# Backward half of a graph layer: target rows by a plain load and a product, scatter-additions in pairs

## The chip, the cores and the metric
The kernel runs on one core of a Trainium2 chip. The core has five engines with a queue of their own each: TensorE (PE in the profile, PEld for its weight loads), VectorE (DVE), ScalarE (ACT), GpSimd (POOL) and SyncE (SP), and 16 DMA engines that they share. Each engine works through its queue in order and waits at semaphores. The metric is the device time of one launch, in microseconds.

## The reference
`x` has 100000 nodes of 128 channels; 25000 edges go from `src` to `dst`, and `dst` is sorted. Four layers follow one another, each on `h = relu(layernorm(x))`. The one that matters here is the third (layer 2 counted from 0):
```python
def _mean_aggregate(feat, src, dst, num_nodes):
    summed = jax.ops.segment_sum(feat[src], dst, num_segments=num_nodes)
    deg = jax.ops.segment_sum(jnp.ones((src.shape[0],), feat.dtype), dst, num_segments=num_nodes)
    return summed / jnp.maximum(deg, 1.0)[:, None]
...
fwd_neigh = _mean_aggregate(feat, src, dst, n)
bwd_neigh = _mean_aggregate(feat, dst, src, n)
h = jnp.concatenate((h_self, fwd_neigh, bwd_neigh), axis=1)
rst = h @ W.T
```
The backward mean adds up, for each source node, the rows of its targets. The weights are multiplied in first, so what is gathered and added are rows of `h @ W_fwd` and `h @ W_bwd`.

## The kernel before
Nodes without an edge need no neighbours and go through all four layers as plain dense blocks ("ticks") that are spread over the whole program as filler. Nodes with edges live in compact tables of "slots": 25000 for targets (D) and 25000 for sources (S). Edges come in 200 tiles of P = 125, eight tiles (J = 8) to an iteration, so every stage has 25 iterations. The stages are A and B (layer 0), C (layer 1 and the projections of the second layer), D (neighbour sums of layer 2), E (end of layer 2, start of layer 3) and F (sums of layer 3). Between stages all engines meet.

Stage D is the one that the change touches. In iteration i it does this with edges:
- POOL gathers eight tiles of forward rows into `fu` (`sources`, from `fwd2`) and eight tiles of target rows into `bv` (`targets`, from `bwd2`). Both go through the helper at L716, so the trace names them by their tiles.
- PE makes the carry over tile ends (L814), the sums of runs of equal targets (L846) with the equality matrices `runs.S`, which an earlier stage stored in `eq_rows` and SP loads again, and in `backs` (L1895) the product of `Q` (which edges of a tile have the same source, made by DVE) and `bv`.
- ACT takes the products out of PSUM: L855 the runs, L1870 (`keep_back`) the backward sums, into `bs`, in three groups of 2, 3 and 3 tiles.
- POOL adds `bs` to `back_sums` in HBM by scatter-addition, one tile at a time (L1794). A row that is met twice within a tile goes to a pad row; rows may repeat between tiles, so each addition waits until the one before has landed.
- DVE divides and adds (L1846 to L1852), and SP moves rows.

Beside this two ticks run per iteration: eight units of statistics (DVE L466 on), `norm` (ACT L519), transposes (PE L537), copies out of PSUM (ACT L551), products (PE L566, L569), and ends (DVE L668 to L680).

The order on each queue is not found at run time. `pipeline` sorts the steps of an engine by the table `places`: the whole part of a number says how many loop passes late a step runs, the fraction where in the pass it stands. The functions `keep_back` and `add_back` are tied by `s_freed`: POOL counts it up as it passes the wait before an addition, and ACT may overwrite a group of `bs` only after that. `tail=3` runs the last passes outside the loop.

Of the kernel before, what the change touches and what calls it, by code (L numbers as in the profile page):

```python
# [25 lines left out]
i32 = mybir.dt.int32  # L26
ALU = mybir.AluOpType
# [3 lines left out]
P = 125  # L31
J = 8
B = P * J
C = 128
# [80 lines left out]
def gnn_program(nc, x, src_pt, dst_pt, run_last, run_last_before, run_end_before, dst_next_pt, src_row, dst_row, dst_prev_row,  # L115
# [23 lines left out]
    back = dram("back_sums", [2 * E + P, CW])  # L139
# [87 lines left out]
    pads = keep("pads", [P, J])  # L227
# [5 lines left out]
    with ExitStack() as ctx:  # L233
# [54 lines left out]
        def _(pool):  # L288
# [10 lines left out]
            GP.iota(pads[:, :], [[0, J]], base=2 * E, channel_multiplier=1,  # L299
# [459 lines left out]
    class Runs:  # L759
# [5 lines left out]
        def __init__(self, ctx, tag, V, width, s_row, carry_bank, banks, drow=None, stored=None):  # L765
# [8 lines left out]
            self.S, self.ends = t("S", [P + 1, J, P]), t("ends", [P, J * R])  # L774
# [11 lines left out]
        def load(self, sp, i):  # L786
            wait_sp(sp, self.s_sum, START + i * self.n)
            split_load(sp, self.S.rearrange("p j q -> p (j q)"), eq_rows[bass.ds(i * (P + 1), P + 1), :], self.s_row)

        def store(self, sp, i):  # L790
            wait_sp(sp, self.s_eq, START + i + 1)
            split_load(sp, eq_rows[bass.ds(i * (P + 1), P + 1), :], self.S.rearrange("p j q -> p (j q)"), self.stored)
# [6 lines left out]
        def equalities(self, v, i):  # L799
# [5 lines left out]
            DV.tensor_tensor(self.S[:, :, :], by_tile(self.drow),  # L805
# [28 lines left out]
        def sums(self, *gs):  # L834
            def do(pe, i):
# [4 lines left out]
                for g in gs:  # L840
# [3 lines left out]
                    for j in self.groups[g]:  # L844
                        to = self.bank(g)[:, j - self.groups[g][0], :]
                        ins = PE_.matmul(to, self.S[:, j, :], self.V[:, j, :], start=True, stop=True)  # L846
# [20 lines left out]
    with ExitStack() as ctx:  # L867
# [41 lines left out]
        s_eqst = sem_of(ctx, "A_equalities_stored")  # L909
        runs = Runs(ctx, "A", V_all, 2 * C, s_dr, c_bank[:, 0:2 * C], [t_bank], drow=drow, stored=s_eqst)  # L910
# [59 lines left out]
        def _(sp):  # L970
            share = back.rearrange("(p r) c -> p (r c)", p=P)
# [53 lines left out]
            sp.wait_ge(s_eqst, START + 32 * EIT)  # L1025
            sp.wait_ge(s_zero, START + 32 * (CLEAR // J * EIT + bool(NBACK % EIT)))
# [697 lines left out]
    with ExitStack() as ctx:  # L1724
# [7 lines left out]
        bs, Q = tile("bs", [P, J, CW]), tile("Q", [P, J, P])  # L1732
        srow = tile("srow", [P, B], i32)
# [3 lines left out]
        from8, to8 = tile("from8", [P, J], i32), tile("to8", [P, J], i32)  # L1737
# [4 lines left out]
        s_from, s_to, s_ix = sem("sources_copied"), sem("targets_copied"), sem("index_copied")  # L1742
        s_freed = sem("adds_passed")
        s_fu, s_bv, s_add = (dma_sem(ctx, "D_" + n) for n in ("src_rows", "dst_rows", "back_added"))
        s_dr, s_sr, s_sl, s_eq = sem("dst_row"), sem("src_row"), sem("self_loaded"), sem("equalities_ready")
        s_B, s_Bs = sem("back_in_psum"), sem("back_kept")
        runs = Runs(ctx, "D", fu_all, CW, s_dr, b_bank[0][:, 2 * CW:3 * CW], [t_bank])
# [406 lines left out]
```

## Time and profile before
| | |
|---|---|
| median of 3 runs | 6333.89 us (6332.55 to 6367.4) |
| profiled execution | 6339.26 us |
| its span | 6337.5 us |
| busy, share of the span | PE 67%, DVE 63%, ACT 59%, POOL 58% |
| stage D, 3612 to 5082 us | PE 1083.8, ACT 923.5, POOL 937.8, DVE 825.8 us busy |
| granted TensorE clock | 0.787 over the span |

A share of the span is a mean over stages that have different limits. What the change does must be read inside stage D, iteration by iteration.

### The profile page before, as it was taken

Reading aid. Unit: us, or ns where it says so; the run is one execution under the profiler, and the core shown is the slowest. Engines: PE = TensorE matmul, PEld = TensorE weight load, DVE = VectorE, ACT = ScalarE, POOL = GpSimd, SP = SyncE. Lnnn points to the kernel's source line nnn. Section 1 sums busy time; section 2 is a strip of 40 time slices with the busy share of each in tenths; the row PEclk is TensorE's granted clock in tenths of the full one; section 3 lists DMA queues with packets and bytes.
Section 4 is the critical chain, followed back from the end, with each engine's and each line's share of the span. In section 5 each row is a group of like instructions: output and inputs, shape, how many; then the busy total and the mean of one; then the engine's idle time right before and its main releaser. Section 6 shows DMA issues by size and latency. Waiting matters only on the chain. (4 is left out here: it accounts for less than half of the span.)

```text
span 6337.5 us, 108751 instructions
## 1 busy us (share of the span) xinstructions
PE 4260.4 (67%) x25379; PEld 3500.3 (55%) x25379; DVE 4019.9 (63%) x12689; ACT 3738.7 (59%) x8956; POOL 3668.9 (58%) x3078
## 2 busy tenths in 40 slices
PE   2677667678888875777777687777777567742222
PEld 2555555557777764666666565656666456632121
DVE  5777777667777756888888665555556467731111
ACT  2777676678888864666666576666666445520000
POOL 4666666223555007777777366666666535457777
PEclk9888888889999986777777788877888777765555
DMA  3666666345677542444444344443444389952222
GB/s 99 189 181 189 180 191 177 108 119 155 152 165 165 165 143 71 107 112 107 113 108 106 99 102 105 104 100 86 104 105 105 67 213 236 232 130 75 76 76 68
DMA packets 699857, 821.44 MB, mean 130 GB/s; under 512 B 226054, under 2 KB 537926, under 8 KB 699795
## 3 DMA queue, kind: packets, MB, share of 16 engines
q1 hardware_dynamic: 452659, 694.51, 39.4%
q0 software_dynamic: 246848, 126.27, 11.4%
q14 instruction: 45, 0.37, 0.0%
q8 instruction: 17, 0.28, 0.0%
q10 hardware_dynamic: 288, 0.01, 0.0%
HBM read 450.57 MB, written 371.66 MB: 130 GB/s over the span
## 5 line engine op out<-in xcount | busy, mean ns | idle before, releaser
L1794 POOL DMA_INDIRECT back_sums<-D_bs,D_idx x200 | 415.2, 2076 | 339.1 <-DMA back_sums<-D_bs,D_idx 237.3
L519 ACT ACTIVATE D_h<-xl,D_off,D_sm 125x128 f32<-125x128 f32 x1200 | 476.9, 484 | 11.5 <-DVE D_off L504 11.2
L721 POOL DMA_INDIRECT slot_of<-B_slot,B_lead x250 | 310.3, 1241 | 219.2 <-issue 120.0
L814 PE MATMUL F_carry<-F_pu,F_run_ends 125*9 125x129 f32 x400 | 88.4, 414 | 435.3 <-DMA F_pu<-proj,F_from 435.3
L537 PE MATMUL D_tp<-ident,D_h 125*128 125x125 f32 x1600 | 266.4, 303 | 168.7 <-ACT D_h L519 168.7
L721 POOL DMA_INDIRECT out<-E_x4S,E_put x200 | 258.0, 1290 | 201.2 <-issue 115.8
L2078 DVE TENSOR_SCALAR F_rc<-F_run_total 125x8 f32<-125x8 f32 x25 | 5.2, 209 | 572.9 <-ACT F_run_total L855 572.9
L531 PE MATMUL A_gram<-A_h 125*128 125x129 f32 x1600 | 262.8, 330 | 146.2 <-ACT A_h L519 145.7
L551 ACT ACTIVATE D_hT<-D_tp 128x500 f32<-128x500 f32 x400 | 222.6, 580 | 226.8 <-PE D_tp L537 221.5
L716 POOL DMA_INDIRECT C_pv<-proj,C_sd x200 | 305.9, 1530 | 76.5 <-issue 76.5
L716 POOL DMA_INDIRECT C_ss<-slot_of,C_src x200 | 302.6, 1513 | 76.5 <-issue 53.4
L531 PEld LDWEIGHTS A_gram<-A_h 125*128 125x128 f32 x1600 | 245.8, 239 | 171.3 <-ACT A_h L519 157.7
L716 POOL DMA_INDIRECT C_pu<-proj,C_pu x200 | 255.5, 1277 | 128.2 <-DVE C_run_kept L1630 72.8
L519 ACT ACTIVATE A_h<-A_xg,A_shift,A_scale 125x128 f32<-125x128 f32 x800 | 318.0, 481 | 18.1 <-DVE A_shift L504 18.0
L820 ACT ACTIVATE F_run_kept<-F_carry 9x129 f32<-9x129 f32 x25 | 6.7, 268 | 528.4 <-PE F_carry L815 528.4
L716 POOL DMA_INDIRECT A_xv<-x,A_dst x200 | 269.2, 1346 | 84.4 <-issue 81.0
L537 PEld LDWEIGHTS D_tp<-ident,D_h 125*128 125x128 f32 x1600 | 199.5, 156 | 212.1 <-ACT D_h L519 178.6
L180 POOL DMA_DIRECT2D scratch<-slot_v x14 | 8.0, 572 | 532.2 <-POOLq L190 503.3
L814 PEld LDWEIGHTS F_carry<-F_pu,F_run_ends 125*9 125x9 f32 x400 | 51.3, 133 | 467.9 <-issue 441.7
L716 POOL DMA_INDIRECT A_xu<-x,A_src x200 | 256.0, 1280 | 85.3 <-issue 82.4
L716 POOL DMA_INDIRECT D_bv<-bwd,D_to x200 | 257.6, 1288 | 80.9 <-issue 79.9
L716 POOL DMA_INDIRECT F_pu<-proj,F_from x200 | 258.2, 1291 | 77.6 <-issue 53.3
(460 smaller groups left out, 15022.6 us busy)
## 6 DMA issues: line engine op xcount, KB each, us to landing
A_xg<-x SPq DMA_DIRECT2D x100, 448.0 KB
back_sums<-A_zero SPq DMA_DIRECT2D x50, 451.5 KB
D_x<-x SPq DMA_DIRECT2D x50, 448.0 KB
out<-D_final SPq DMA_DIRECT2D x50, 448.0 KB
A_drow<-dst_row SPq DMA_DIRECT2D x25, 492.2 KB
A_srow<-src_row SPq DMA_DIRECT2D x25, 488.3 KB
D_srow<-src_row SPq DMA_DIRECT2D x25, 488.3 KB
E_backD<-back_sums SPq DMA_DIRECT2D x25, 451.5 KB
```

The source lines that it names most:

```text
L180: pool.dma_start(scratch[0:1, :], slot_v[0:1, 0:1]).then_inc(sem, 16)
L519: ins = AC.activation(h[:, j, 0:C], self.u[k].x[:, j, :], ACT.Relu, scale=scale[:, j:j + 1], bias=shift[:, j:j + 1])
L531: ins = PE_.matmul(self.gram_bank[:, 0:CW], h[:, j, 0:C], h[:, j, :], start=False, stop=False)
L537: ins = PE_.transpose(self.tp[half][:, j * P:(j + 1) * P], h[:, half * HALF + j, 0:C], ident[0:P, 0:P])
L551: AC.activation(hT[:, half * HALF * P:(half + 1) * HALF * P], self.tp[half][:, 0:HALF * P], ACT.Copy).then_inc(self.s_hT, 1)
L716: return GP.indirect_dma_start(out=to, out_offset=None, in_=table, in_offset=bass.IndirectOffsetOnAxis(ap=index, axis=0))
L721: return GP.indirect_dma_start(out=table, out_offset=bass.IndirectOffsetOnAxis(ap=index, axis=0), in_=of, in_offset=None, bounds_check=lim ...
L814: PE_.matmul(out_, self.ends[:, j * R:(j + 1) * R], self.V[0:P, j, :], start=j == 0, stop=False)
L820: AC.activation(self.kept[:, :], self.carry_bank[0:R, :], ACT.Copy).then_inc(self.s_kept, 1)
L1794: GP.indirect_dma_start(out=back[:, :], in_=bs[:, n, :], in_offset=None, compute_op=ALU.add, out_offset=bass.IndirectOffsetOnAxis(ap=idx8[ ...
L2078: step(DV.tensor_scalar(rc8[:, :], runs.total[:, :, C], 1.0, None, ALU.max))
```

## The change
In stage D the eight gathers of target rows are gone. Edges are sorted by target, and the slot of a target is the place of the last edge of its run, so a tile's target rows, but for the run that goes on past its end, lie in the tile's own stretch of `bwd2`. That stretch is loaded by a plain strided DMA as `Dt` (127 rows by 8 tiles), DVE sets to zero the rows that don't end a run (`mask`), and a product with `runs.S`, loaded with one more row for the tile's last run, writes the target rows to PSUM (`targets` on PE). ACT copies them to `bv` (`keep_targets`). The row of the run that holds a tile's last edge comes from two gathers of 100 rows at the start of D, stored to `run_rows` and loaded one line an iteration. To have their indices in the right layout, stage A stores and reloads `last_slots`.

The scatter-additions now go in pairs. So that two tiles in flight never hit the same row, an edge of the even tile whose source is also in the odd tile is sent to a pad (`hit`, `idx`), and the product for the odd tile takes its share as well (`QX`). The pads are twice as many, POOL waits once per pair, and `places` and the waits on `s_freed` are new on all engines.

```diff
-    back = dram("back_sums", [2 * E + P, CW])
+    back = dram("back_sums", [2 * E + 2 * P, CW])
+    last_slot_row = dram("last_slot_row", [1, T], i32)
+    run_rows = dram("run_rows", [EIT, J * CW])
...
+            sp.dma_start(last_slot_row[:, :], slot_d[P - 1:P, :]).then_inc(s_last, 16)
...
+            sp.wait_ge(s_last, START + 16)
+            for h in range(2):
+                sp.dma_start(last_slots[:, h:h + 1], last_slot_row[:, h * (T // 2):(h + 1) * (T // 2)]
+                             .rearrange("o (k u) -> (o k) u", u=1)).then_inc(s_last, 16)
...
-            def targets(p):
+            for h in range(2):
+                gather(r_all[:, h, 0:C], bwd2[:, :], last_slots[:, h:h + 1]).then_inc(s_rg, 16)
+
+            def add_back(m):
                 def do(pool, i):
-                    if p == 0:
-                        pool.wait_ge(s_bv, FIRST + i * (16 * J))
-                        GP.tensor_copy(to8[:, :], slot_d[:, bass.ds(i * J, J)]).then_inc(s_to, 1)
-                        wait_sw(pool, s_to, START + i + 1)
-                        wait_sw(pool, s_B, START + i * len(GROUPS))
-                    for j in (2 * p, 2 * p + 1):
-                        gather(bv[:, j, 0:C], bwd2[:, :], to8[:, j:j + 1]).then_inc(s_bv, 16)
-                return do
...
-                    wait_sw(pool, s_Bs, i * len(GROUPS) + ((n + 1) // 3 + 1 + START))
-                    pool.wait_ge(s_add, i * (16 * J) + (16 * n + FIRST))
+                    wait_sw(pool, s_Bs, i * len(GROUPS) + ((2 * m + 2) // 3 + 1 + START))
+                    pool.wait_ge(s_add, i * (16 * J) + (32 * m + FIRST))
                     pool.sem_inc(s_freed, 1)
-                    GP.indirect_dma_start(out=back[:, :], in_=bs[:, n, :], in_offset=None, compute_op=ALU.add,
-                                          out_offset=bass.IndirectOffsetOnAxis(ap=idx8[:, n:n + 1], axis=0)).then_inc(s_add, 16)
+                    for n in (2 * m, 2 * m + 1):
+                        GP.indirect_dma_start(out=back[:, :], in_=bs[:, n, :], in_offset=None, compute_op=ALU.add,
+                                              out_offset=bass.IndirectOffsetOnAxis(ap=idx8[:, n:n + 1], axis=0))\
+                            .then_inc(s_add, 16)
...
+            pipeline(pool, 4, [(p, 0, sources(p)) for p in range(4)] + [(4 + m, 1, add_back(m)) for m in range(J // 2)],
+                     places=(0.19, 0.31, 0.44, 0.69, 1.81, 1.94, 2.06, 2.56))
...
+            def load_rows(sp, i):
+                wait_sp(sp, s_bvm, START + i * len(GROUPS))
+                runs.load(sp, i)
+                sp.dma_start(runs.S[P + 1:P + 2].rearrange("p j q -> p (j q)"),
+                             eq_rows[bass.ds(i * (P + 1) + P - 1, 1), :]).then_inc(s_lr, 16)
+
+            def load_targets(sp, i):
+                wait_sp(sp, s_bvm, START + i * len(GROUPS))
+                split_load(sp, Dt[0:P, :, 0:C], rows(bwd2, i), s_Dt)
+                sp.dma_start(Dt[P + 1:P + 2].rearrange("p j c -> p (j c)"), run_rows[bass.ds(i, 1), :]).then_inc(s_Dt, 16)
...
+            sp.wait_ge(s_rr, START + 16)
...
+                for m in range(J // 2):
+                    DV.scalar_tensor_tensor(out=QX[:, m, :], in0=srow[:, (2 * m + 1) * P:(2 * m + 2) * P],
+                                            scalar=s8[:, 2 * m:2 * m + 1], in1=ones_q[:, :], op0=ALU.is_equal, op1=ALU.mult,
+                                            accum_out=hit[:, m:m + 1])
...
+            def mask(v, i):
+                step = ch["mask"].start(v, i)
+                step(DV.tensor_copy(l8[:, :], lead_open[:, bass.ds(i * J, J)]))
+                v.wait_ge(s_Dt, START + i * 48 + 48)
+                DV.tensor_copy(Dt[0:P, :, C], l8[:, :])
+                DV.tensor_tensor(Dt[0:P, :, 0:C], Dt[0:P, :, 0:C], l8[:, :].unsqueeze(2).to_broadcast([P, J, C]),
+                                 ALU.mult).then_inc(s_masked, 1)
...
+            def keep_targets(a, i):
+                a.wait_ge(s_B, START + i * len(GROUPS))
+                for n, g in enumerate(GROUPS):
+                    a.wait_ge(s_bvm, START + i * len(GROUPS) + n + 1)
+                    AC.activation(bv[:, g[0]:g[-1] + 1, :],
+                                  b_bank[n][0:P, 0:len(g) * CW].rearrange("p (j c) -> p j c", c=CW), ACT.Copy).then_inc(s_bv, 1)
...
+            a.wait_ge(s_rg, FIRST + 32)
+            a.dma_start(run_rows.rearrange("i (j c) -> (i j) c", c=CW).rearrange("(h k) c -> k h c", h=2), r_all[:, :, :])\
+                .then_inc(s_rr, 16)
...
+            def targets(pe, i):
+                pe.wait_ge(s_masked, START + i + 1)
+                pe.wait_ge(s_dr, START + i * 32 + 32)
+                pe.wait_ge(s_lr, START + i * 16 + 16)
+                pe.wait_ge(s_Bs, START + i * len(GROUPS))
...
+                        to = b_bank[n][0:P, at:at + CW]
+                        if j % 2:
+                            PE_.matmul(to, QX[:, j // 2, :], bv[:, j - 1, :], start=True, stop=False)
+                        ins = PE_.matmul(to, Q[:, j, :], bv[:, j, :], start=j % 2 == 0, stop=True)
```

On POOL, in the loop of stage D, this stood around the start of an iteration's additions (D_bv are the gathered target rows, D_fu the forward rows, D_idx the copy of the indices):
```order
L716 DMA D_bv<-bwd,D_to 125x128 x2
L1788 ISA
L1789 ISA
L1789 COPY D_idx<-D_idx 125x8
L707 REGISTER_ALU
L707 ISA
L1794 DMA back_sums<-D_bs,D_idx 50125x129
L716 DMA D_fu<-fwd,D_from 125x128 x2
L1792 REGISTER_ALU
L1794 DMA back_sums<-D_bs,D_idx 50125x129
```
There every addition was followed by two gathers. Now the same place reads so:
```order
L719 DMA D_fu<-fwd,D_from 125x128 x6
L1802 REGISTER_ALU
L1805 DMA back_sums<-D_bs,D_idx 50250x129 x2
L719 DMA D_fu<-fwd,D_from 125x128 x2
L1797 ISA
L710 REGISTER_ALU
L1799 ISA
L1799 COPY D_idx<-D_idx 125x8
L710 ISA
L1805 DMA back_sums<-D_bs,D_idx 50250x129 x2
```
The last pair of an iteration has six gathers ahead of it and two behind it; behind the first pair (the last row) comes the second, and then at the head of the loop the third, with no gather between them.

On PE the sums and the backward product stood like this (D_T are the sums of runs, D_tp the transposes of a tick, D_B the banks of the backward sums):
```order
L846 MATMUL D_T<-D_fu,D_run_S 125x129 x2
L566 MATMUL D_mm<-bias_bn,ones 125x512
L569 MATMUL D_mm<-W_bn,D_hT 125x128 x4
L566 MATMUL D_mm<-bias_bn,ones 125x512
L569 MATMUL D_mm<-W_bn,D_hT 125x128 x4
L528 REGISTER_ALU
L537 MATMUL D_tp<-ident,D_h 128x125 x4
L528 REGISTER_ALU
L537 MATMUL D_tp<-ident,D_h 128x125 x4
L1895 MATMUL D_B<-D_bv,D_Q 125x129 x8
```
and the end of the loop now reads
```order
L849 MATMUL D_T<-D_fu,D_run_S 125x129 x3
L1947 REGISTER_ALU
L1952 MATMUL D_B<-D_Dt,D_run_S 125x129 x8
L572 MATMUL D_mm<-W_self,D_hT 125x128 x8
L418 REGISTER_ALU
L418 COMPARE_AND_BRANCH
```
The product that makes the target rows (L1952) is new and stands behind the sums of the same iteration; the backward product itself comes half a pass later, in the next pass of the loop.

## Rows read from the trace of the kernel before

**Rows 1.** Busy time by stage: stretch, length, busy (count) of PE, PEld, DVE, ACT, POOL, clock, DMA.
```profile
1215.00:2110.00 895.00, 727.85 (x4950) 611.99 (x4951) 662.24 (x2217) 731.61 (x1789) 335.71 (x352) 0.91 0.59 144
3612.00:5082.00 1470.00, 1083.77 (x6350) 866.65 (x6350) 825.81 (x2858) 923.46 (x2325) 937.76 (x679) 0.79 0.42 96
```
**Rows 2.** POOL's first copy of each iteration of D, and the third of them.
```profile
L1767 POOL COPY D_from<-slot_s x25: 190/965/1570, 3624.1 to 4954.2; 125x8 int32 x22, 125x8 int32<-125x8 int32 x3
...
3699.71 1.57 POOL L1767 COPY D_from<-slot_s 125x8 int32<-125x8 int32 x1
```
**Rows 3.** Busy time, columns as in 1: ten iterations of stage D, then stage B.
```profile
4042.00:4610.00 568.00, 434.14 (x2544) 347.24 (x2544) 331.97 (x1153) 373.40 (x941) 377.58 (x273) 0.80 0.44 101
1300.00:2050.00 750.00, 618.24 (x4267) 523.34 (x4268) 572.81 (x1902) 626.39 (x1531) 323.73 (x340) 0.92 0.66 158
```
**Rows 4.** Groups by line, POOL, the same ten iterations.
```profile
L1794 POOL DMA_INDIRECT back_sums<-D_bs,D_idx x81 | 168.3, 2078 | 127.0 <-DMA back_sums<-D_bs,D_idx 82.8 <-issue 38.0 <-ACT D_bs L1870 6.1
```
**Rows 5.** Timeline of POOL in stage D: start, duration, instruction, idle before.
```profile
4246.41 0.20 POOL L1789 COPY D_idx<-D_idx 125x8 int32 x1
4247.85 2.03 POOL L1794 DMA_INDIRECT back_sums<-D_bs,D_idx  x1 [1.23 <-ACT D_bs L1870]
4250.18 1.24 POOL L716 DMA_INDIRECT D_fu<-fwd,D_from  x1 [0.30 <-issue]
4251.72 1.21 POOL L716 DMA_INDIRECT D_fu<-fwd,D_from  x1 [0.31 <-issue]
4253.73 2.01 POOL L1794 DMA_INDIRECT back_sums<-D_bs,D_idx  x1 [0.80 <-issue]
...
4267.36 2.01 POOL L1794 DMA_INDIRECT back_sums<-D_bs,D_idx  x1 [1.93 <-DMA back_sums<-D_bs,D_idx]
...
4277.55 2.01 POOL L1794 DMA_INDIRECT back_sums<-D_bs,D_idx  x1 [5.11 <-DMA back_sums<-D_bs,D_idx]
...
4280.93 1.24 POOL L716 DMA_INDIRECT D_fu<-fwd,D_from  x1 [1.17 <-issue]
```
**Rows 6.** Timeline of POOL at the end of stage D, first and last of eight additions.
```profile
5031.14 2.00 POOL L1794 DMA_INDIRECT back_sums<-D_bs,D_idx  x1 [1.11 <-ACT D_bs L1870]
...
5072.34 1.98 POOL L1794 DMA_INDIRECT back_sums<-D_bs,D_idx  x1 [3.90 <-DMA back_sums<-D_bs,D_idx]
```
**Rows 7.** Waits in the ten iterations: total, times, longest.
```profile
PE D_tp L537 <- ACT D_h L519: 60.5, 66, 2.6
...
PE D_B L1895 <- DMA D_bv<-bwd,D_to: 49.4, 5, 10.5
...
ACT D_bs L1870 <- POOLq L1793: 23.6, 5, 5.7
```
**Rows 8.** Busy time, columns as in 1, two short stretches of one iteration.
```profile
4258.00:4268.00 10.00, 8.66 (x63) 7.18 (x63) 9.44 (x28) 8.57 (x23) 6.64 (x5) 1.00 0.58 145
4278.00:4290.00 12.00, 11.90 (x48) 10.34 (x49) 1.75 (x4) 2.60 (x7) 8.67 (x8) 0.50 0.35 73
```
**Rows 9.** Timeline of PE, columns as in 5.
```profile
4224.18 2.01 PE L569 MATMUL D_mm<-W_self,D_hT 128*125 128x128 f32 x16 [0.25 <-ACT D_hT L551]
...
4278.10 3.81 PE L1895 MATMUL D_B<-D_bv,D_Q 125*125 125x129 f32 x16 [9.42 <-DMA D_bv<-bwd,D_to]
```
**Rows 10.** Groups and lines with the shapes that the change adds (third: stage A, min/median/max ns).
```profile
L1870 ACT ACTIVATE D_bs<-D_B 125x387 f32<-125x387 f32 x20 | 9.0, 476 | 23.6 <-POOLq L1793 23.6
L1848 DVE TENSOR_TENSOR D_meanb<-D_run_total,D_rc 125x1024 f32<-125x1024 f32 x10 | 12.2, 1224 | 0.3
L1047 DVE SCALAR_TENSOR_TENSOR A_junk<-A_srow,A_s,A_upper x200: 335/345/408, 62.1 to 1109.7; 125x125 f32<-125x125 int32 x100
```
**Rows 11.** DMA issues: name, queue, count, us from issue to landing.
```profile
D_fu<-fwd,D_from POOLq DMA_INDIRECT x80, 3.4
```
**Rows 12.** Timeline of ACT and of PE at the start of stage D.
```profile
3617.32 3.19 ACT L519 ACTIVATE D_h<-xl,D_off,D_sm 125x128 f32<-125x128 f32 x8 [0.47 <-DVE D_off L504]
...
3643.58 3.61 PE L814 MATMUL D_B<-D_fu,D_run_ends 125*9 125x129 f32 x16 [7.41 <-DMA D_fu<-fwd,D_from]
```

More of the change, by code:

```diff
@@ L759, in gnn_program, with __init__ @@
     class Runs:
-        def __init__(self, ctx, tag, V, width, s_row, carry_bank, banks, drow=None, stored=None):
+        def __init__(self, ctx, tag, V, width, s_row, carry_bank, banks, drow=None, stored=None, rows=P + 1):
             self.stored = stored
@@ L773, in __init__ @@
             s = lambda n: sem_of(ctx, f"{tag}_run_{n}")
-            self.S, self.ends = t("S", [P + 1, J, P]), t("ends", [P, J * R])
+            self.S, self.ends = t("S", [rows, J, P]), t("ends", [P, J * R])
             self.on, self.kept, self.total = t("on", [R, R]), t("kept", [R, width]), t("total", [P, J, width])
@@ L1753, in gnn_program @@
         pl = st.plan
-        ch = {n: Chain(sem("step_" + n), c) for n, c in (("source", 1), ("finish", 3))}
+        ch = {n: Chain(sem("step_" + n), c) for n, c in (("source", 3), ("finish", 3), ("mask", 1))}
         start_semaphores()
@@ L1853, in _ @@
             pipeline(v, st.period, st.vector({**ticks[0].ends(), **ticks[1].ends()})
-                     + [runs.take_rows, same_source, finish], tail=3,
-                     places=(1.3, 1.22, 1.58, 1.42, 1.34, 1.62, 1.5, 1.46, 1.78, 1.54, 1.98, 1.9, 1.66, 2.1,
-                             1.94, 1.82, 2.14, 2.06, 2.02, 2.26, 2.18, 2.38, 0.86, 1.74, 2.7))
+                     + [runs.take_rows, same_source, finish, mask], tail=3,
+                     places=(1.4, 1.33, 1.67, 1.52, 1.44, 1.71, 1.63, 1.56, 1.87, 1.79, 1.98, 1.9, 1.83, 2.1,
+                             2.02, 1.94, 2.25, 2.17, 2.06, 2.37, 2.29, 2.48, 0.75, 1.6, 2.21, 1.13))
         @block.scalar
@@ L1886, in carry @@
                 runs.carry(pe, i)
+            def targets(pe, i):
[3 more added lines that the diff above has]
+                pe.wait_ge(s_Bs, START + i * len(GROUPS))
+                for n, g in enumerate(GROUPS):
+                    for j in g:
+                        at = (j - g[0]) * CW
+                        ins = PE_.matmul(b_bank[n][0:P, at:at + CW], runs.S[:, j, :], Dt[:, j, :], start=True, stop=True)
+                    ins.then_inc(s_bvm, 1)
             def backs(pe, i):
-                pe.wait_ge(s_bv, FIRST + i * (16 * J) + 16 * J)
+                pe.wait_ge(s_bv, START + i * len(GROUPS) + len(GROUPS))
                 pe.wait_ge(s_eq, START + i + 1)
```

78 lines of the change are left out of this document (47 added, 31 removed).

## The prediction
> **What bounds the kernel now.** The change is almost all in stage D, so I read the busy times by stage first: D takes 1470 us, 23% of the span, and no engine there is busy for more than 74% of it [rows 1]. POOL starts an iteration every 57.0 us once the pipeline is full: from the third start, 3699.7, to the 25th, 4954.2, there are 22 periods [rows 2]. In ten iterations from 4042 to 4610 the period is 56.8 us, with 43.4 us of PE, 37.3 of ACT, 33.2 of DVE and 37.8 of POOL in each [rows 3].
>
> POOL is busy for 37.8 us but never free. Behind an addition come two gathers, and the next addition starts 5.88 us after the one before, 0.80 us after the second gather's end [rows 5]. At the stage's end, with no gathers between, eight additions still start 5.9 us apart (41.2 us over seven intervals): 2.0 us on POOL and 3.9 us until the sum has landed [rows 6]. So eight serial additions cost 8 x 5.9 = 47.2 us whether or not gathers fill the gaps; 1.4 us for the copy of the indices (4246.41 to 4247.85) and about 0.5 for the other copies make 49.1 us. The other 7.7 us are late landings, such as the 10.2 us from 4267.36 to 4277.55 [rows 5]; the wait for landings is 8.3 us an iteration in all [rows 4].
>
> Who waits for POOL shows in the waits: PE 4.9 us an iteration for gathered target rows, up to 10.5 at once, and ACT 2.4 us for the buffer that the next addition frees [rows 7]. After such a wait TensorE's clock is at 0.50 (1.2 GHz), as from 4278 to 4290 behind 9.42 us of idleness; from 4258 to 4268 it is 1.00 (2.4 GHz) [rows 8, 9]. So POOL's chain sets the period, and its stalls also make PE slower.
>
> **POOL's part.** Eight gathers and one copy go. With two additions back to back a pair takes 2.0 + 0.3 (the gap between POOL's DMAs) + 5.9 = 8.2 us until it has landed, if the second lands as one alone does. First to second and second to third pair: 8.2 each. Behind the third come the copy and six gathers: 2.3 to the second addition, 3.4 to the first gather (4277.55 to 4280.93), five more by 1.54, 2.0 to the next pair: 15.4, which covers a landing even if it is late. Behind the fourth come two gathers, which are hidden, and the index copy, which waits for the landing: 8.2 + 1.4 = 9.6. Sum 41.4 us [rows 5, 6]. Of the 7.7 us of late landings three of eight waits are still exposed: 2.9 us, or all of it if it strikes just those. POOL needs **44.3 to 49.1 us**.
>
> **The engines' parts.** PE gets 12 matmuls, which the trace counts as two records each. Sixteen records take 2.01 us at the high clock and 3.81 us at the low one [rows 9], so 24 cost 3.0 or 5.7 us. ACT gets three copies, 0.48 us for three tiles: 1.3 us, to 38.7. DVE gets one product of 125x1024 (1.22 us), four of 125x125 with an accumulator (0.35 us and a short read each) and small ones, about 3.5 us, to 36.7 [rows 10]. SP gets one more load of 500 KB and two single rows; DMA is 44% busy, and eight gathers of as many bytes go. I cost that at nothing: each has about a sixth of a pass ahead of its reader in the order, some 8 us. If Dt were late, DVE would stand at `mask` with a tick's ends behind it.
>
> For PE the clock decides. At a mean of 0.80, 60% of the time is at the high clock, where the work goes 1/0.53 times as fast, so 43.4 us are 43.4 x (0.6 + 0.4 x 0.53) = 35.2 us of work at the high clock, and 38.2 with the addition. Its idle time is 13.4 us; 4.9 go with the gathers, and 8.5 stay (6.0 of them short waits for ACT's `norm`) [rows 3, 7]. If the clock stays at 0.80, the period is 43.4 + about 4 + 8.5 = 55.9 us; if it is 1.00 throughout, 38.2 + 8.5 = 46.7. In stage B, where no POOL chain stops PE and PE and ACT are busy for 82% and 84%, the clock is 0.92 [rows 3]; at that, 38.2 / 0.925 + 8.5 = **49.8 us**. I take this, since B is the nearest row: the same units, densely fed. ACT at B's share would need 38.7 / 0.835 = 46.3 us, less than PE. So POOL (at most 49.1) gives up the bound to PE.
>
> The clock has a rule in the Trainium skill too. By "TensorE: Matmul & The Clock Gate" (Part 1) the throttled state is the default and sustained activity releases it, so removing POOL's stalls should give the high clock back; the trace agrees (0.50 behind the wait of 9.42 us, 1.00 in the dense stretch). Taken to its end the rule gives 46.7 us; without it the period would be 55.9.
>
> **The edges.** At the start of D the last rows must be gathered (two gathers, 3.1 us, landing 3.4 us [rows 11]) before ACT leaves its first wait, and ACT's store must land before SP loads anything. ACT's first `norm`, now at 3617.3, starts when POOL's semaphores are primed (3624.1) and the rows are in, about 3631: 14 us later. PE stood still for 7.4 us at 3643.6 for the forward rows [rows 2, 12], which takes up some of it: 7 to 14, I take +10. At the end the last eight additions take 3 x 8.2 + 2.3 = 26.9 instead of 41.2 us: -14. The second period, still short, shrinks by about 4. Three small DMAs at the end of stage A: up to 3, taken whole.
>
> **Sum.** 22 x (57.0 - 49.8) = 158, + 14 + 4 - 10 - 3 = 163 us less. The profiled execution took 6339.3 (span 6337.5, 1.8 around it), so 6176; it lies 5.4 above the median of the runs, which leaves **6170 us**, 2.6% faster.
>
> **The rivals.**
> - *The clock stays high throughout* (the rule taken to its end): period 46.8, POOL still within its range and ACT at 46.3. 22 x 10.2 + 5 = 229: 6105 us. For it: short gaps like 0.25 us leave the clock at 1.00. Against: B has those gaps only and is at 0.92. Chance 17%.
> - *Pairs don't overlap*: the second landing comes as late as one behind the other, a pair costs 11.8, and POOL's three exposed waits bring 41.4 + 3 x 3.6 + 2 = about 53.5. 22 x 3.5 + 5 = 82: 6252 us. For it: late landings of 10 us exist already. Against: gathers 1.54 us apart overlap without waiting. 15%.
> - *The new DVE work holds POOL up.* POOL's copy of indices took 0.97 us in the median at one place and 0.20 at another [rows 2, 5], while additions average 2.08 us against 1.98 with DVE idle [rows 4, 6]; with the upper POOL bound and all of some 2.8 us of new two-input work on top, the period is 51.9, 22 x 5.1 + 5 = 117: 6217 us. 5%. This is what the Trainium skill says in "SBUF — State Buffer" (SBUF: two separate sides): VectorE with two inputs in SBUF and a GpSimd instruction that reads SBUF exclude each other. The long copies agree with it, the additions hardly show it.
> - *Slower: PE gets a new wait in place of the old.* L1952 waits for mask, for two loads and for all three `keep_back`, the last of which waits for POOL's first pair. If PE stands there as long as it stood at L1895 (4.9 us) and the clock therefore stays at 0.80: 55.9 + 4.9 = 60.8 us, 22 x 3.8 = 84 more, less the 5: 6413 us. It decides from 1.1 us of such waiting on. For it: the same banks are filled twice a pass. Against: in the order a third of a pass lies between kept and needed. 8%.
> - *Nothing on PE improves*: the old wait goes, the clock stays: 55.9, 22 x 1.1 + 5 = 29: 6305 us. 5%.
>
> My forecast has the remaining 50%; its own range is 6125 to 6215. The range of 8 in 10 takes in the high clock, the non-overlapping pairs and DVE's hold: **6045 to 6295**. One per cent, about what a measurement can tell from no change, is 63 us. Faster by more: 50 + 17 + 5 and most of the 15, 0.80. Within: 0.12. Slower: 0.08.
>
> **What would show it.** A period of POOL's starts near 50 us; additions in pairs 2.3 us apart, and 8.2 us from pair to pair at the end of the stage; the granted clock in stage D above 0.88; no wait of PE over 3 us at L1965. It would be wrong if PE waited at L1952, if ACT's waits for POOL at `keep_back` grew, or if pairs stood 11 us or more apart at the stage's end.

## The result and the profile after

The changed kernel takes **6077.01 us** (median of 4 runs, 6074.31 to 6086.83) against 6337.88 us (6332.55 to 6367.4) for the kernel before, run beside it: a ratio of **0.9581, 95% interval 0.9554 to 0.9608**, so 4.2% less. The forecast was 6170, the range 6045 to 6295. The profiled execution took 6086.8 us (span 6085.1), 252.4 less than the profiled execution before.

In the changed kernel the copy of the indices of the source rows, with which POOL starts an iteration of D, is L1784, the scatter-addition L1805, the product with the stored equalities L1952, and the product that the old one at L1895 became L1965. POOL's copies (min/median/max ns, first and last start), as in [rows 2]:

```profile
L1784 POOL COPY D_from<-slot_s x25: 189/981/2076, 3626.5 to 4723.3; 125x8 int32 x23, 125x8 int32<-125x8 int32 x2
```

The third starts at 3702.03, so 22 periods take 1021.3 us: **46.4 us each**, where it was 57.0. Busy times of the whole stage and of ten iterations, columns as in [rows 1, 3]:

```profile
3614.00:4838.00 1224.00, 968.40 (x6950) 783.78 (x6950) 895.86 (x3234) 942.42 (x2403) 698.90 (x457) 0.92 0.56 119
3800.00:4260.00 460.00, 387.08 (x2776) 313.20 (x2776) 353.13 (x1279) 375.69 (x958) 277.77 (x181) 0.94 0.58 123
```

The clock went from 0.80 to 0.94. PE is now busy for 84% of a period and ACT for 82%, close to their shares in stage B (82% and 84%, from [rows 3]); POOL is busy for 60%. The group of POOL's additions in these ten iterations, as in [rows 4], and the waits, as in [rows 7]:

```profile
L1805 POOL DMA_INDIRECT back_sums<-D_bs,D_idx x81 | 165.6, 2044 | 136.9 <-DMA back_sums<-D_bs,D_idx 99.3 <-issue 25.3 <-ACT D_bs L1922 12.2
```
```profile
POOL back_sums L1805 <- DMA back_sums<-D_bs,D_idx: 99.3, 20, 8.5
...
PE D_B L817 <- DMA D_fu<-fwd,D_from: 42.4, 8, 7.9
...
ACT D_bs L1922 <- POOLq L1803: 21.0, 8, 4.7
...
POOL D_idx L1799 <- DMA back_sums<-D_bs,D_idx: 8.8, 5, 4.2
PE D_B L1965 <- ACT D_bv L1913: 7.4, 10, 0.8
PE D_tp L540 <- ACT D_h L522: 6.1, 29, 0.2
```

Three things are to be seen. POOL waits 9.9 us a period for additions to land ahead of the next one, and 0.9 more ahead of the copy of the indices: more than before (8.3 of a longer period). The only wait put down to another engine are the 1.2 us between that copy and the first pair. The rest of its idle time has no releaser in the profile: gaps of 0.3 to 1.2 us between its own instructions and a few longer ones, up to 5.3 us. PE's wait for gathered target rows is gone, but it waits 4.2 us a period for forward rows, again gathered by POOL, where it hardly did before. And PE's many short waits for ACT's `norm`, 6.0 us a period before [rows 7], are down to 0.6. One iteration on POOL, columns as in [rows 5]:

```profile
4175.90 2.18 POOL L719 DMA_INDIRECT D_fu<-fwd,D_from  x1 [0.31 <-issue]
4178.38 2.43 POOL L1805 DMA_INDIRECT back_sums<-D_bs,D_idx  x1 [0.30 <-issue]
4185.91 2.01 POOL L1805 DMA_INDIRECT back_sums<-D_bs,D_idx  x1 [5.10 <-issue]
4188.22 1.26 POOL L719 DMA_INDIRECT D_fu<-fwd,D_from  x1 [0.30 <-issue]
4189.79 1.25 POOL L719 DMA_INDIRECT D_fu<-fwd,D_from  x1 [0.30 <-issue]
4191.37 0.19 POOL L1799 COPY D_idx<-D_idx 125x8 int32 x1 [0.33 <-DMA back_sums<-D_bs,D_idx]
4192.78 2.03 POOL L1805 DMA_INDIRECT back_sums<-D_bs,D_idx  x1 [1.22 <-ACT D_bs L1922]
4195.11 2.01 POOL L1805 DMA_INDIRECT back_sums<-D_bs,D_idx  x1 [0.30 <-issue]
4200.89 1.98 POOL L1805 DMA_INDIRECT back_sums<-D_bs,D_idx  x1 [3.76 <-DMA back_sums<-D_bs,D_idx]
4203.17 1.97 POOL L1805 DMA_INDIRECT back_sums<-D_bs,D_idx  x1 [0.30 <-issue]
4211.85 1.98 POOL L1805 DMA_INDIRECT back_sums<-D_bs,D_idx  x1 [6.71 <-DMA back_sums<-D_bs,D_idx]
4214.13 1.97 POOL L1805 DMA_INDIRECT back_sums<-D_bs,D_idx  x1 [0.30 <-issue]
4215.33 0.97 POOL L1784 COPY D_from<-slot_s 125x8 int32 x1
```

The first pair behind the copy of the indices goes out 2.33 us apart and the next pair follows after 8.1. The one after that comes only 10.96 us later: while its predecessor was landing, SP issued a burst of eleven DMAs (first and last):

```profile
4203.95 0.36 SPq L110 DMA_DIRECT2D out<-D_final  x1
...
4210.56 0.33 SPq L112 DMA_DIRECT2D self_D<-D_sumb  x1
```

At the end of the stage, where there are no bursts and no gathers, first and last of four pairs, as in [rows 6]:

```profile
4785.94 2.00 POOL L1805 DMA_INDIRECT back_sums<-D_bs,D_idx  x1 [1.11 <-ACT D_bs L1922]
4788.25 1.98 POOL L1805 DMA_INDIRECT back_sums<-D_bs,D_idx  x1 [0.31 <-issue]
4794.08 1.98 POOL L1805 DMA_INDIRECT back_sums<-D_bs,D_idx  x1 [3.85 <-DMA back_sums<-D_bs,D_idx]
...
4812.52 1.98 POOL L1805 DMA_INDIRECT back_sums<-D_bs,D_idx  x1 [0.30 <-issue]
```

Two additions in flight have both landed 5.8 us after the second one's start. One alone takes as long [rows 6], so the second lands no later for having the first ahead of it.

Over the eleven iterations from 3800 to 4330 the third pair's delay goes with SP's activity. Where SP issued at most six DMAs since the second pair's start, the third pair came 5.9 to 6.0 us behind the second addition (three iterations); with eight, 7.5 and 7.6; with ten or eleven, 8.5 to 10.5 (six iterations). That is a correlation, and no run took the bursts away.

**Where the 252.4 us of the span went.** From D's first start on POOL to its first copy: 11.1 to 8.7 us, -2.4. The first two periods together: 75.6 and 75.5, nothing (the first fell from 26.1 to 19.3 us, the second grew from 49.5 to 56.2). Twenty-two periods: -233.2. From the 25th start to the end of D: 126.9 to 97.7, -29.2. Against that D starts 4.8 us later, and what follows D is 7.7 us longer in this execution. Stage A accounts for the later start: a row near its end (L1216, now L1226, memset of `N_col` on DVE) moved from 1206.2 to 1214.8.

### The profile page after: what moved, and what is told of

The parts are those of the page before. It is cut to its first block and busy times, and to the rows that moved or that the text cites. A ratio compares the mean times of both kernels' runs of the same rounds, so it can differ in the third digit from the quotient of the medians.

```text
span 6085.1 us, 110402 instructions
## 1 busy us (share of the span) xinstructions
PE 4141.0 (68%) x25979; PEld 3412.8 (56%) x25979; DVE 4078.8 (67%) x13043; ACT 3758.5 (62%) x9031; POOL 3441.1 (57%) x2855
## 5 line engine op out<-in xcount | busy, mean ns | idle before, releaser
L1805 POOL DMA_INDIRECT back_sums<-D_bs,D_idx x200 | 409.1, 2045 | 348.0 <-DMA back_sums<-D_bs,D_idx 260.5
L817 PE MATMUL F_carry<-F_pu,F_run_ends 125*9 125x129 f32 x400 | 89.1, 416 | 431.2 <-DMA F_pu<-proj,F_from 431.2
L719 POOL DMA_INDIRECT D_fu<-fwd,D_from x200 | 270.8, 1354 | 112.2 <-issue 84.0
L817 PEld LDWEIGHTS F_carry<-F_pu,F_run_ends 125*9 125x9 f32 x400 | 51.3, 133 | 464.4 <-issue 438.1
L724 POOL DMA_INDIRECT out<-F_outb,F_lead x200 | 239.8, 1199 | 82.9 <-issue 82.9
L724 POOL DMA_INDIRECT slot_of<-A_slot,A_once x150 | 191.5, 1276 | 164.3 <-DMA slot_of<-A_slot,A_once 125.8
L540 PE MATMUL B_tp<-ident,B_h 125*128 125x125 f32 x1400 | 196.0, 281 | 110.3 <-ACT B_hT L554 86.6
```

The costliest lines, as they stand in the source:

```text
L540: ins = PE_.transpose(self.tp[half][:, j * P:(j + 1) * P], h[:, half * HALF + j, 0:C], ident[0:P, 0:P])
L719: return GP.indirect_dma_start(out=to, out_offset=None, in_=table, in_offset=bass.IndirectOffsetOnAxis(ap=index, axis=0))
L724: return GP.indirect_dma_start(out=table, out_offset=bass.IndirectOffsetOnAxis(ap=index, axis=0), in_=of, in_offset=None, bounds_check=lim ...
L817: PE_.matmul(out_, self.ends[:, j * R:(j + 1) * R], self.V[0:P, j, :], start=j == 0, stop=False)
L1805: GP.indirect_dma_start(out=back[:, :], in_=bs[:, n, :], in_offset=None, compute_op=ALU.add, out_offset=bass.IndirectOffsetOnAxis(ap=idx8[ ...
```

## The experiments

Two theories stood against each other. **The chain theory**: POOL's chain of additions and gathers still sets the period. It would be 41.4 us by the prediction's own sum, plus 5.0 of late landings. **The engine theory**: PE (and beside it ACT), at stage B's busy share and clock, is the bound, as predicted. A variant of the first says that a loop runs over PE, ACT and POOL, in which the carry's product and the forward rows gathered for it hold everything. Where an expectation has a letter for a theory, it says itself what that theory is; I use the words above. "Period" is always from the 3rd to the 25th start of POOL's iteration.

**E1. Loaded target rows, but one addition at a time.**

```diff
 for n in (2 * m, 2 * m + 1):
+    if n % 2:
+        wait_sw(pool, s_add, i * (16 * J) + (16 * n + FIRST))
     GP.indirect_dma_start(out=back...
```


> The changed kernel, but the second addition of a pair waits until the first has landed, as before the change; everything else, the order included, stays. Theory A (POOL's chain of additions and the forward gathers in it set the period, 46.4 us in the changed kernel): a pair takes 2 x 5.9 = 11.8 instead of 8.2 us, four pairs 14.4 us more, less what was idle anyway: period 57 to 61 us, 6330 to 6430 us. Theory B (PE at its higher clock sets the period, and POOL has slack): POOL was idle for some 18 us of 46, so most of the 14.4 us is absorbed: under 50 us, under 6170 us.

Measured: 6466.62 us (6459.35 to 6477.35), ratio 1.0202 [1.018, 1.0225], period 61.3 us. That is above even the chain theory's 57 to 61 us and 6330 to 6430, and far from the engine theory's 50. The kernel is **slower than the one before**, by 4.3 us a period. POOL's timeline shows why:

```profile
4174.49 2.03 POOL L1807 DMA_INDIRECT back_sums<-D_bs,D_idx  x1 [0.30 <-issue]
4180.39 2.00 POOL L1807 DMA_INDIRECT back_sums<-D_bs,D_idx  x1 [3.87 <-DMA back_sums<-D_bs,D_idx]
...
4218.28 2.58 POOL L1807 DMA_INDIRECT back_sums<-D_bs,D_idx  x1 [3.90 <-DMA back_sums<-D_bs,D_idx]
4220.06 0.99 POOL L1784 COPY D_from<-slot_s 125x8 int32 x1
4222.21 1.26 POOL L719 DMA_INDIRECT D_fu<-fwd,D_from  x1 [1.15 <-issue]
```

Eight additions cost 5.9 us each as before. But in the new order six forward gathers stand in one gap: from 4218.28 to 4222.21 are 3.9 us, and six gathers up to the next addition take another 9.9 (4164.62 to 4174.49 one iteration earlier). That is 13.8 us in place of 5.9. The prediction's 49.1 us for the serial chain plus these 7.9 make 57.0; the other 4.3 us are for the most part late landings. In this order, taking eight gathers off POOL gains nothing by itself, since they lay in gaps that the serial additions leave anyway. Compared with the changed kernel, pairing is worth 14.9 us a period, which is more than the 4 x 3.6 = 14.4 us of four landings hidden.

**E2 and E2b. Pairs, but target rows gathered.** Two of the eight target gathers come behind each pair. The product L1952, the mask and the copies are gone. E2b moves the last two gathers ahead of the fourth pair.

```diff
+    for j in (2 * p, 2 * p + 1):
+        gather(bv[:, j, 0:C], bwd2[:, :], to8[:, j:j + 1]).then_inc(s_bg, 16)
...
-                     places=(0.19, 0.31, 0.44, 0.69, 1.81, 1.94, 2.06, 2.56))
+                     places=(0.19, 0.31, 0.44, 0.69, 1.81, 1.94, 2.06, 2.56, 0.85, 0.97, 1.1, 1.58))   # E2
+                     places=(0.19, 0.31, 0.44, 0.69, 1.81, 1.94, 2.06, 2.56, 0.85, 0.97, 1.1, 1.5))    # E2b
```


> The changed kernel with target rows gathered again (eight gathers an iteration, two behind each pair; no load of Dt, no mask, no product for them, no copies to bv); the pairs stay. Theory A: the gathers fill the gaps behind the first three pairs, and POOL's chain is 9.2 + 8.2 + 19.4 + 12.6 = 49.4 us, with late landings 50 to 53: some 6190 us (6160 to 6250), so the pairs give most of the gain. Theory C (the load and the product give most of it, since PE's wait for gathered rows is what mattered): 54 us or more, 6270 us or more.

> The run with gathered target rows and pairs again, with the last two target gathers ahead of the fourth pair instead of behind it. In that run PE waited 15.9 us an iteration for gathered rows. If the place of the last two gathers is what held it up (a ring: last gather, product, copy, four pairs, last gather), the ring loses a pair's 4.6 us and more: period 51 to 54 us, 6200 to 6290 us. If gathering into one buffer costs this in any order, because the gathers can start only behind the product and the pairs must follow it: 56 us or more, 6320 us or more.

Measured: E2 6364.27 us (6361.83 to 6373.85), ratio 1.0043 [1.0028, 1.0058], period 57.8; E2b 6292.78 (6289.54 to 6302.34), ratio 0.9928 [0.9904, 0.9953], period 54.8. Waits of E2 in ten iterations (3900 to 4476):

```profile
PE D_B L1976 <- DMA D_bv<-bwd,D_to: 159.2, 10, 16.6
...
POOL back_sums L1817 <- issue: 123.3, 78, 7.1
```

E2 is far above the chain theory's 6160 to 6250 us and within the 6270 or more of the rival named in its expectation; E2b is just above its better case (6200 to 6290). Neither settles that question, as the waits show. PE stands for 16 us a period waiting for target rows that POOL fetches too late. In E2b it is 95.7 us in seven waits, 13.7 each. POOL's own instructions are not what fills the period: sixteen gathers at 1.54, eight additions at 2.3 and the copies, about 2.4, make 45.5 us, an estimate from [rows 5], and the period is 57.8. POOL hardly waits for landings any more, but it stands idle for 12.3 us a period ahead of additions, for which the profile names no releaser. ACT's copies into `bs` (L1933) and the first additions of the two pairs that need them show what it is:

```profile
4037.49 0.39 ACT L1933 ACTIVATE D_bs<-D_B 125x258 f32<-125x258 f32 x1 [13.75 <-PE D_B L1976]
4038.94 2.02 POOL L1817 DMA_INDIRECT back_sums<-D_bs,D_idx  x1 [3.29 <-issue]
...
4052.28 0.85 ACT L1933 ACTIVATE D_bs<-D_B 125x387 f32<-125x387 f32 x2
...
4054.21 2.02 POOL L1817 DMA_INDIRECT back_sums<-D_bs,D_idx  x1 [6.86 <-issue]
```

In all ten iterations the first pair starts 1.06 us behind the end of ACT's first copy and the second pair 1.07 or 1.08 us behind the end of its later copies. Those two places on ACT were taken over from the changed kernel and lie 14.5 to 15.0 us apart. In E2b the second pair stands 1.07 or 1.08 us behind ACT's copies in all ten iterations from 3900 as well. So what holds these two kernels is a ring over POOL's gathers, PE's product, ACT's copies and POOL's pairs, in an order that was not made for them. They are no price of pairing alone, and whether a fitting order with gathered rows would come nearer to 46 us was not tried. The four kernels in one table, period in us:

| | one addition at a time | in pairs |
|---|---|---|
| target rows gathered | 57.0 (before) | 57.8, 54.8 (E2, E2b) |
| target rows loaded | 61.3 (E1) | 46.4 (the change) |

**Both halves together give the gain; in the orders tried one alone loses, and the other alone gives at most 2.2 us a period.** E1, E2 and E2b run in orders that were made for another kernel. With loaded rows and the forward gathers spread over the gaps, a serial chain would take 49.1 us and its late landings, an estimate from the prediction's sum; eight serial additions alone are 47.2, so 46.4 needs the pairs. That it needs the loaded rows is not shown beyond these two orders.

**E3. The kernel before, with 20 idle products of PE ahead of `backs`.** This tells whether the clock bounded anything before.

```diff
 def backs(pe, i):
+    pe.wait_ge(runs.s_kept, START + i + 1)
+    for _ in range(20):
+        PE_.matmul(b_bank[0][0:P, 2 * CW:2 * CW + C], ident[0:P, 0:P], W["gea"][0:P, :], start=True, stop=True)
     pe.wait_ge(s_bv...
```


> The kernel before the change with 20 matmuls of 125x128 whose result nobody reads, on PE ahead of the backward product of each iteration, where PE waits for gathered rows. They keep TensorE busy and so should raise the granted clock in the stage from 0.80 to 0.85 or more. Theory A (POOL's chain sets the period of 57 us before the change, the low clock only follows from it): 6320 to 6370 us. Theory B (the low clock is a cause of its own): the other matmuls run faster and the period falls by 2 us or more, under 6290 us.

Measured: 6354.43 us (6335.12 to 6367.76, 8 runs), ratio 1.0023 [1.0008, 1.0038], period 57.25. Its row for the same stretch as the first of [rows 3]:

```profile
4042.00:4610.00 568.00, 455.18 (x2909) 372.44 (x2908) 324.40 (x1119) 365.04 (x919) 370.16 (x269) 0.87 0.44 98
```

The clock rises from 0.80 to 0.87 and the time does not fall. PE takes some time for the added products, but it still stands idle for 11.3 us a period. So the low clock of the kernel before did not set its period.

**E5. The changed kernel with one addition of each pair left out.** The two theories part here: POOL's chain becomes lighter by four additions, while PE, ACT and DVE do what they did.

```diff
-for n in (2 * m, 2 * m + 1):
+for n in (2 * m,):
```


> The changed kernel without the second scatter-addition of each pair (half of the backward sums are left out); everything else, the order included, stays. Each exposed wait falls from 8.2 to 5.9 us, POOL's chain to about 5.9 + 5.9 + 13.1 + 7.3 = 32 us and late landings. Theory A (the chain of additions sets the 46.4 us): the period falls to what ACT and PE allow, 42 to 45 us, 5980 to 6050 us. Theory D (with the additions in pairs the dense work of ACT and PE, 82% and 84% busy, has become the bound): 45.5 us or more, 6050 us or more.

Measured: 5957.3 us (5951.2 to 5974.02), ratio 0.9404 [0.9378, 0.9431], period **41.4**, a little below the 42 to 45 us expected by the chain theory. Ten iterations of it, columns as before:

```profile
3800.00:4220.00 420.00, 384.07 (x2854) 315.45 (x2853) 364.13 (x1309) 385.26 (x986) 214.00 (x145) 1.00 0.55 132
```

Taking additions off POOL (and their rows off the DMA engines), and nothing off PE or ACT, takes 5.0 us off the period. PE needs 37.9 us a period at a clock of 1.00, with 3.5 us idle, and ACT 38.0. So neither PE nor ACT bounded the changed kernel at 46.4, and the engine theory falls. At 41.4 PE is busy for 91% and ACT for 92%. Whether these two are the bound here stays open, since POOL still waits 13.8 us a period for landings (in these ten iterations 77.9 us ahead of additions and 60.1 ahead of the copy of the indices).

**E4. The last sums of runs on PE (`runs.sums(2)`, place 1.11 to 0.94), their copy on ACT (1.47 to 1.225) and the first forward gathers on POOL (0.19 to 0.0) earlier in the order.** This is for the variant theory: the next carry needs these sums and gathers.

```diff
-                     places=(0.19, 0.31, 0.44, 0.69, 1.81, 1.94, 2.06, 2.56))
+                     places=(0.0, 0.31, 0.44, 0.69, 1.81, 1.94, 2.06, 2.56))
...
-                              1.64, 1.53, 1.43, 1.74, 1.67, 1.57, 1.84, 1.78, 1.6, 0.98, 1.12, 1.19, 1.47, 1.71,
+                              1.64, 1.53, 1.43, 1.74, 1.67, 1.57, 1.84, 1.78, 1.6, 0.98, 1.12, 1.19, 1.225, 1.71,
...
-                              1.61, 1.57, 0.66, 0.8, 0.89, 1.11, 0.93, 1.39))
+                              1.61, 1.57, 0.66, 0.8, 0.89, 0.94, 0.93, 1.39))
```


> The changed kernel in another order: PE sums the last two tiles of runs right behind the target product instead of half a tick later, ACT takes them out earlier, and POOL starts the forward gathers of the next iteration between its second and third pair, where it stands idle. Theory A': the period is a ring (last sum of an iteration, gathers with a pair among them, carry, sums), 45.6 us long, and the edit takes about 5 us of waiting from it; ACT's 82% share then leaves 44 to 45.5 us: 6020 to 6060 us. Theory B: nothing changes, within 0.3% of 6077 us.

Measured: 6084.23 us (6079.45 to 6086.93), ratio 0.9597 [0.958, 0.9614], period 45.9. That is no gain in time over the change's 0.9581, though the period is 0.5 us shorter: in its profiled execution POOL's first iteration of D starts 10.4 us later. For differences as small as these the period tells more than the time. PE waits at L817 for 39.0 us in ten iterations, where the changed kernel has 46.2, and for ACT in part of them; the waits of this kernel (3800 to 4260):

```profile
PE D_B L817 <- DMA D_fu<-fwd,D_from: 22.8, 8, 3.9
PE D_B L817 <- ACT D_bs L1922: 16.2, 2, 8.2
...
POOL D_idx L1799 <- DMA back_sums<-D_bs,D_idx: 28.8, 10, 5.4
```

POOL's wait at the copy of the indices rose from 8.8 to 28.8 us. Moving that work mostly moved the waits, so the variant fell in this form.

**E6. Stage D stores 32 of 125 rows of each result block.** The price of the store bursts.

```diff
+                    for h in range(2):
+                        sp.dma_start(to[16 * h:16 * h + 16], tick.final[16 * h:16 * h + 16]).then_inc(tick.s_stored, 16)
```


> The changed kernel, where stage D stores only 32 of 125 rows of each dense block of the result (the rest of those output rows is left out): 0.75 MB less of some 4.5 MB that SP moves an iteration, in the bursts behind which POOL's additions land late; the number of DMAs stays. Theory A with late landings: m1 to m2 falls from 10 toward 8.2 us, the period by 0.5 to 2 us, 6035 to 6065 us. Theory D (dense work is the bound): no change, within 0.3% of 6077 us.

Measured: 6068.43 us (6055.4 to 6077.23), ratio 0.9564 [0.9539, 0.9588], period 45.8. The interval overlaps that of the change. Three quarters of the stored bytes are worth at most some 0.7 us a period, so the store's bytes are not what makes landings late by 5.

**E8. E4 with the load of `self_D` earlier on SP as well.**

```diff
-places=(1.05, 1.35, 1.45, 1.85, 0.95, 1.55, 2.75, 1.15, 0.65, 1.25))
+places=(1.05, 1.35, 1.45, 1.85, 0.95, 1.2, 2.75, 1.15, 0.65, 1.25))
```


> The order of e4_sums_early, and on SP the load of selfb ahead of the move of the carry, behind which SP stands 14 us and then issues five large transfers at once. The third pair's wait, which falls into that burst, should lose about 2 us if the burst makes landings late: period from 45.9 to 44 to 45.3 us, 6050 to 6075 us. If dense work is the bound (theory D), no change: 6080 us.

Measured: 6119.41 us (6108.2 to 6127.64), ratio 0.9656 [0.9632, 0.9679], period 47.4. A miss: it is slower than E4. In its trace POOL's wait for landings at the index copy is 52.0 us in ten iterations, where E4 has 28.8.

**E9. The indices of the additions copied in two halves into two tiles**, so that the copy does not wait until the pair before has landed. **E10: E9 and E4 together.**

```diff
-        idx8 = tile("idx8", [P, J], i32)
+        idx8 = [tile(f"idx8{h}", [P, J // 2], i32) for h in range(2)]
...
-                    if m == 0:
-                        pool.wait_ge(s_add, FIRST + i * (16 * J))
+                    if m % 2 == 0:
```


> The changed kernel, with the copy of the indices in two halves (tiles 0 to 3 ahead of the first pair, 4 to 7 ahead of the third), each in a tile of its own, so that neither waits for the landing of the pair before. Theory A (POOL's chain sets the 46.4 us): the 1.4 us between landing and first pair go: period 44.8 to 45.6 us, 6040 to 6060 us. If a millisecond's part of the period were set elsewhere (by PE's wait for the forward rows, whose gathers don't move here against the third pair), nothing changes: 6070 to 6085 us.

> The split copy of the indices together with the order of e4_sums_early, whose period was 45.9 us but whose time was not below the changed kernel's. Theory A: 45.9 less 1.4: 44 to 45 us, 6030 to 6060 us. Theory of a second bound near 45.9 (gathers, carry, sums in a ring): no gain over e4_sums_early, 6075 to 6090 us.

Measured: E9 6088.43 us (6085.28 to 6094.82), ratio 0.9612 [0.9592, 0.9631], period 46.4; E10 6061.62 (6059.16 to 6073.35), ratio 0.9571 [0.955, 0.9593], period 45.3. E9 is a miss for the chain theory in its simplest form: the copy waits for nothing, and no time comes back. In eleven iterations from 3800 the first pair comes 10.4 us behind the fourth where it was 11.2, but the third comes 11.4 behind the second where it was 10.4: the next landing is later by what was gained. With the order of E4 as well the period shrinks by 1.1 us, 0.5 of which E4 has alone. In E10 POOL's wait ahead of additions for ACT's copies is 3.5 us a period, where the changed kernel has 1.2, and it waits 1.0 us for PE's sums. This fits a second path that ends almost together with POOL's chain near 46 us; which one it is was not shown. E10 came out between its two expectations. It has the lowest median of the kernels that compute everything, but its interval overlaps that of the change, so it is not shown to be faster.

**E12. The kernel before with only the second set of pad rows in `back_sums`.** One run, for the later end of stage A.

```diff
-[2 * E + P, CW]
+[2 * E + 2 * P, CW]
```


> The kernel before the change with 125 more pad rows in back_sums and nothing else. In the seven kernels with the change stage A ended at 1203 to 1211 us, in two without it at 1200. If the layout of back_sums, which A clears (402 rows to a partition instead of 401), costs this, A ends at 1207 or later here too and the next stage starts some 8 us later; if the added DMAs of the last slots cost it, A ends at 1200 to 1201.

Measured: 6337.02 us, period 56.4. The row of stage A's end in this kernel:

```profile
L1216 DVE MEMSET N_col<- x1: 59/59/59, 1214.3 to 1214.3; 128x1 f32 x1
```

Before, it stood at 1206.2, after the change at 1214.8. With the pad rows alone stage A ends 8 us later; the small DMAs at its end, to which the prediction gave 3 us, are not needed to explain it. The size of the effect varies: the row stands at 1205.7 and 1206.2 in the two kernels without the pads, and between 1210.0 and 1218.7 in the eleven with them. With the pads `back_sums` has 402 rows for each partition that clears it, not 401. Why that is slower was not tried.

## Why the prediction was right, and where it was off

The direction and the range held, and so did the account of the kernel before; what bounds the kernel after was named wrongly. The time came out 93 us (1.5%) lower than the forecast, and a range 250 us wide took that in. By its steps:

- **POOL's chain before: right.** E1 shows the serial additions as 5.9 us each whatever lies between, and E3 that a higher clock alone buys nothing.
- **POOL's chain after: right in its structure.** Predicted were 8.2 + 8.2 + 15.4 + 9.6 = 41.4 us from pair to pair, and up to 49.1 with late landings. From 3800 to 4330 the eleven iterations average 8.1, 10.4, 16.3 and 11.2, together 46.0. The excess is 4.6 us, and I took 2.9 as a low value for it. About 3 us are where they were expected, in late landings: 2.2 us at the third pair and some 0.6 at the copy of the indices. The other terms were not in the sum: 1.0 us because the second addition of the fourth pair starts 3.3 us behind the first in the mean and not 2.3, and 0.9 us in the stretch with the six gathers, where POOL never waits for a landing.
- **"POOL gives up the bound to PE": wrong**, and this step made the forecast 22 x (49.8 - 46.4) = 75 us too high, most of the 93. The term 38.2 / 0.925 + 8.5 = 49.8 us was mis-sized. The work was right: E5 measures 37.9 us of PE at the full clock, where I had 38.2. Two things were not. The 8.5 us of idle time that "stay" were not fixed: PE's short waits for `norm` fell from 6.0 to 0.6 us a period. They did not fall because the period got shorter: E1, with a period of 61.3 us, has 0.6 as well (6.3 us in ten iterations), E3, in the order before, 6.6. They went with the new order of the queues; which place in it did that was not tried. And stage B's 0.92 was taken as the clock that such work gets, although B's busy share is no limit of these engines: E5 runs at 1.00 with PE and ACT at 91% and 92%. Measured are 39.1 us of PE and 7.4 of idleness, 4.2 of which wait for POOL's forward rows. PE's need is 41.4 or less, and POOL, whose waits in these iterations are almost all for landings, was the later one at 46.4. That value lay in the prediction's own interval of 44.3 to 49.1.
- **The edges.** The start was +10 and came out at -2: ACT's first `norm` did move, from 3617.3 to 3640.0, but before the change PE then waited for the forward rows until 3643.6 anyway [rows 12]; now it is there at 3645.8, 2.5 us earlier counted from D's start. The later `norm` fell into a wait that was larger than I allowed. The second period was to shrink by 4 and grew by 6.7, against 6.8 less in the first; together that is 0. The end was -14 and came out at -29. The last four pairs took 26.6 us, as worked out (26.9). What I had left out is the 1.35 periods between the 25th start and the first of them: 76.9 to 62.6 us, -14 more. Stage A was +3 and ends 8.6 us later, of which 4.8 are left at D's start.
- **The sum.** Predicted 158 + 14 + 4 - 10 - 3 = 163; measured 233.2 + 29.2 + 0.1 + 2.4 = 264.9 within D, less 4.8 at its start and 7.7 behind it.
- **The rivals.** "The clock stays high throughout", with 46.8 us and 6105, came nearest, but not for its reason: the clock is 0.94, and the period is POOL's. The rule of the Trainium skill behind it ("TensorE: Matmul & The Clock Gate", Part 1: sustained activity releases the throttle) agrees: 0.80 before, 0.94 now, and 1.00 in E5, where POOL stalls PE least; E3 adds that a released clock is worth nothing where PE isn't the bound. "Pairs don't overlap" is refuted by the 8.1 us from pair to pair; its sum was wrong as well, since 41.4 + 3 x 3.6 + 2 is 54.2 and not 53.5, which would make 6267 us. DVE's hold on POOL does not show in the additions (2.04 us in the mean, 2.08 before), and the long copies, which I took as a sign of it, follow POOL's own order (last section). "PE waits at L1952" did not happen: no such wait is among the rows. E1 shows that slower was to be had, by another way that was no rival: the six gathers in one gap without the pairing.

**What is open.** What ends last at 45 to 46 us: E4, E6, E8, E9 and E10 each move it by 1.1 us at most, and only E5 by 5. Whether the loaded rows are needed beside the pairs, since E2 and E2b were held by ACT's places. And whether the late landings come from SP's bursts: they fall together in the trace, but E6 took away bytes, not DMAs, and no run took the bursts away.

## What to carry to other kernels

Before giving the bound to the next engine, ask of each of its waits what would keep it in the new kernel. Here 6 us of short waits went with the new order of the queues, so PE's floor was nearer to its work at the full clock, and a neighbouring stage's busy share was no limit. A serial chain of landings hides other work of its engine at little cost; in E1 taking that work away gained nothing while the chain stayed serial. When a half of a change is taken out, its order on the other queues has to be made anew, or the run measures the order: E2's additions stood behind ACT's copies. Count the periods from the first start to the end of the last iteration's work, not from start to start.

## What the runs showed of the hardware

- Two scatter-additions issued 2.3 us apart have both landed 5.8 us after the second one's start; one alone takes 5.9 us.
- In 2 of 11 iterations POOL starts the second addition of the fourth pair 7.3 to 7.5 us behind the first and not 2.3 (4178.38 and 4185.91 above), with nothing recorded that it waits for. In the iteration shown SP issues eight DMAs from 4175.6 to 4180.4. That the one causes the other was not tested.
- A gather next to that burst took 2.18 us on POOL and an addition 2.43, against 1.21 and 1.98 otherwise.
- In the median, a small copy on POOL takes about 0.98 us where an addition stands right ahead of it and 0.20 where a gather does. `D_from` has 0.98 in the median in the changed kernel, behind an addition, and 0.20 in E2, behind a gather. E9 has both for one instruction:

```profile
4054.51 1.25 POOL L719 DMA_INDIRECT D_fu<-fwd,D_from  x1 [0.30 <-issue]
4055.76 0.21 POOL L1798 COPY D_idx<-D_idx 125x4 int32 x1
...
4068.99 1.99 POOL L1804 DMA_INDIRECT back_sums<-D_bs,D_idx  x1 [0.30 <-issue]
4070.18 1.01 POOL L1798 COPY D_idx<-D_idx 125x4 int32 x1
```

  The long copies start 0.8 us before the recorded end of that addition. The Trainium skill ("SBUF — State Buffer", SBUF: two separate sides) says that VectorE with two inputs in SBUF and a GpSimd instruction that reads SBUF exclude each other. The copies need no such rule, and no run here tests it.
- 125 more rows in a 26 MB array in HBM made the stage that clears it 8 us longer (E12, one run); over the eleven kernels with these rows it is 4 to 13 us.
